# The square root of the q and k norms taken one cycle later, behind the next chunk's copy

**Profile.** One profiled execution on the slowest core, in us unless ns is written; L12 is line 12 of the kernel. 1 busy time (PEld: TensorE's weight loads), 2 busy tenths in 40 slices (PEclk: granted clock), 3 DMA queues, 4 the chain that ended last, 5 costly groups with the idle time before them and its releaser, 6 DMA issues. The chain is left out here.

```text
span 1499.6 us, 20655 instructions
## 1 busy us (share of the span) xinstructions
PE 1202.6 (80%) x5833; PEld 848.2 (57%) x5835; DVE 939.3 (63%) x1863; ACT 636.5 (42%) x1496; POOL 401.2 (27%) x363
## 2 busy tenths in 40 slices
PE   3649999988999997986749662505999999999993
PEld 2436777766777766875749660302555555555552
DVE  4677888857888874443523357510567778877774
ACT  1343333322333332322225532202667777777672
POOL 1531222201222211224664345462011212031302
PEclk9778999998999998995569875755699999999997
DMA  3001111100111103940346501344010111011100
GB/s 100 0 1 36 35 31 31 37 3 23 37 31 31 37 13 99 132 105 1 106 130 197 155 1 24 95 142 126 0 57 14 50 36 43 29 52 33 29 1 1
DMA packets 103844, 78.97 MB, mean 53 GB/s; under 512 B 24924, under 2 KB 93632, under 8 KB 103645
## 3 DMA queue, kind: packets, MB, share of 16 engines
q1 hardware_dynamic: 98684, 67.28, 18.0%
q0 software_dynamic: 5088, 10.83, 2.1%
HBM read 43.03 MB, written 23.17 MB: 44 GB/s over the span
## 5 line engine op out<-in xcount | busy, mean ns | idle before, releaser
L694 POOL TENSOR_TENSOR grad_h_hl<-grad_h,grad_h_hl 128x512 fp32r<-128x512 f32 x64 | 82.8, 1294 | 348.9 <-ACT grad_h_hl L673 348.9
L2298 PE MATMUL bank<-dyn_w,expert_hidden 128*128 x320 | 133.6, 501 | 0.0
L681 ACT CAST grad_r_hl<-bank 128x128 fp32r<-128x128 f32 x64 | 17.0, 266 | 221.2 <-PE bank L644 221.2
L2176 POOL DMA_INDIRECT out<-result,row_number x40 | 39.9, 998 | 196.3 <-DVE result L2428 187.2
L2414 DVE TENSOR_SCALAR softplus<-ctrl_b 128x1152 f32<-128x1152 f32 (+1 forms) x40 | 34.2, 855 | 80.2 <-ACT ctrl_b L2382 80.2
L636 PEld LDWEIGHTS bank<-grad_hT,theta_proj 128*128 128x128 f32 x512 | 68.4, 195 | 6.5 <-ACT grad_hT L676 0.8
L636 PE MATMUL bank<-grad_hT,theta_proj 128*128 128x128 f32 x512 | 69.0, 279 | 0.0
L1487 ACT ACTIVATE moe_hT<-bank,b_by_feature 128x128 f32<-128x128 f32 x156 | 44.5, 367 | 55.2 <-PE bank L1455 55.2
L703 DVE SCALAR_TENSOR_TENSOR grad_s<-grad_sig,bank 128x512 f32<-128x512 f32 x64 | 44.1, 688 | 37.3 <-ACT grad_sig L667 37.2
L617 PE MATMUL bank<-grad_dval,grad_k 128*128 128x512 f32 x128 | 65.5, 593 | 0.0
L619 PE MATMUL bank<-grad_dgate,grad_k 128*128 128x512 f32 x128 | 65.4, 592 | 0.0
(11 more groups left out here) (483 smaller groups left out, 3446.5 us busy)
## 6 DMA issues: line engine op xcount, KB each, us to landing
tile_w<-expert_w_rows SPq DMA_DIRECT2D x80, 128.0 KB, 2.4
tile_w1T<-w1T_rows SPq DMA_DIRECT2D x39, 256.0 KB, 3.3
grad_kT<-kT SPq DMA_DIRECT2D x66, 128.0 KB, 2.0
token_rows_sorted<-zeros SPq DMA_DIRECT2D x1, 5440.0 KB, 53.4
grad_k<-ktok SPq DMA_DIRECT2D x64, 64.0 KB, 1.8
w_natural<-L_ffn_w SPq DMA_DIRECT2D x16, 256.0 KB
token_rows<-token_rows_sorted SPq DMA_DIRECT2D x10, 288.0 KB, 5.7
sorted_in<-zeros SPq DMA_DIRECT2D x1, 2574.0 KB, 36.4
```

What stands on the lines that cost most here:

```text
L694: nc.gpsimd.tensor_tensor(hp[a][:, 1, :], h[a][:, :], hp[a][:, 0, :], ALU.subtract).then_inc(m["h_low"], 1)
L2176: pool.indirect_dma_start(out=rows, out_offset=bass.IndirectOffsetOnAxis(ap=ids[:, c * CT + t:c * CT + t + 1], axis=0), in_=xx[u][:, t * P ...
L2298: last = nc.tensor.matmul(cb[:, c0:CTRL], hp[u][:, s, cols], g.w2flat[:, at], start=False, stop=True)
```

**Old kernel.**

| what | value |
|---|---|
| median of 3 runs | 1501.97 us (1496.01 to 1505.78) |
| profiled execution, its own time | 1501.35 us |
| profiled execution, its span | 1499.6 us |
| mean granted clock of TensorE | 0.863 of full speed |
| TensorE busy (matmul) | 1202.6 us, 80% of the span |
| VectorE busy | 939.3 us, 63% |
| ScalarE busy | 636.5 us, 42% |
| GpSimd busy | 401.2 us, 27% |

**Reference program.**

```python
x = x + _L0_attn_ref(_layernorm(x, axis=-1), L0_attn_qkv_w, L0_attn_qkv_b, ...)

def _L0_attn_ref(x, qkv_w, qkv_b, qn_scale, qn_bias, kn_scale, kn_bias, ...):
    qkv = x @ qkv_w + qkv_b
    q, k, v = jnp.split(qkv, 3, axis=-1)
    q = q.reshape(Bx, SNx, HEADS, HD)
    k = k.reshape(Bx, SNx, HEADS, HD)
    q = q / (jnp.linalg.norm(q, axis=-1, keepdims=True) + 1e-06) * qn_scale + qn_bias
    k = k / (jnp.linalg.norm(k, axis=-1, keepdims=True) + 1e-06) * kn_scale + kn_bias
    ...
```

**Patch.** The square root moves from the end of a cycle to the place right behind the `xT` copy of the next cycle. Chunk `t - 1`'s root is now taken in cycle `t`, and the last chunk's in the drain, where it stands at the same point of ScalarE's order as before. Nothing is computed differently.

```diff
             @block.scalar
             def _(act):
+                def root(i, a):
+                    wait(act, ss_ready, i + 1)
+                    nc.scalar.activation(nrm[a][:, :], ss[a][:, :], ACT.Sqrt).then_inc(norm_ready, 1)
+
                 def front(i, a):
                     wait(act, xn_transposed, i + 1)
                     wait(act, v_done, i)
                     nc.scalar.copy(xT[:, :], k.bank[0][:, :]).then_inc(xT_copied, 1)
+                    if from_cycle(i, 1):
+                        root(i - 1, 1 - a)
                     wait(act, v_done, i + 1)
                     nc.scalar.activation(k.vT[:, bass.ds(i * SEQ, SEQ)], k.bank[3][:, :], ACT.Identity,
                                          bias=bv[:, 0:1]).then_inc(v_copied, 1)
                     wait(act, qk_copied, 2 * i + 2)
                     wait(act, ss_ready, i)
                     nc.scalar.activation(sq[:, :], flat(qk[a][:, :, :]), ACT.Square).then_inc(squared, 1)
-
-                def root(i, a):
-                    wait(act, ss_ready, i + 1)
-                    nc.scalar.activation(nrm[a][:, :], ss[a][:, :], ACT.Sqrt).then_inc(norm_ready, 1)
...
                     front(t, a)
                     if from_cycle(t, 2):
                         back(t - 2, a)
-                    root(t, a)
 
                 def drain():
+                    root(CHUNKS - 1, 1)
                     back(CHUNKS - 2, 0)
                     back(CHUNKS - 1, 1)
```

**After the run.** Run time went down by 1.2%.

| | before | after |
|---|---|---|
| median of 20 runs each | 1500.76 us (1489.91 to 1516.26) | 1482.91 us (1475.63 to 1497.96) |
| profiled execution, span | 1499.6 us | 1475.0 us |
| TensorE's mean granted clock | 0.863 | 0.873 |
| first copy of transposed rows to first weight load of the gradient stage | 92.78 us | 76.03 us |

The time falls by 17.9 us; the ratio is 0.9884 with a 95% interval of 0.9861 to 0.9907, so 14 to 21 us of 1501. The prediction was 10 us, with 1484 us as the lower end of its range.

The account below looks back on a forecast made before the run. In the qkv stage no engine was held to be full, a loop of waits from chunk to chunk set the time; 8.6 + 1.5 = 10.1 us off the path gave 1502 - 10 = 1492 us, range 1484 to 1500 us.

Parts of the forecast that it names:

- The place of the copy: qkv stage, ScalarE: the next chunk's copy of transposed rows, late only because of its place, gains 8.6 + 1.5 = 10.1 us.
- 10.0 us of waits: qkv stage, ScalarE: the square root waits for VectorE's reduction of the squares, eight waits, with the copy held behind it.
- 1.39 us for the last root: Drain of the qkv stage: the last root keeps 1.39 us of the 10.0 us, its place being as before; 8.6 us left.
- 0.22 us for each of seven roots: qkv stage, ScalarE: seven copies no longer have the root ahead of them, 0.22 us each, 1.5 us in all.
- The root costs nothing: qkv stage: the root goes where ScalarE waits for the v product, 40.5 us in eight waits, and costs nothing there.
- The clock: qkv stage, TensorE: q and k product took 2.60 or 3.77 us; all eight slow would eat up to 9.4 us.
- the way to a slower kernel: TensorE's clock in the qkv and gradient stages: time could end at 1506 us; chance of slower by over 1% 0.02.
- Other engines: qkv stage: whether another engine steps in; VectorE at chunk 2 just fits, in later chunks copies move by about 1 us.
- the tightest place: qkv stage, chunk 2: copy moves by about 3.0 us, VectorE, adding the bias, was idle 3.05 us; it just fits.
- always there in time: qkv stage: the transposes the copy needs are there earlier, so the copy is late only because of its place.

**Why the prediction was right about the place and wrong about the time.**

**The main cause.** The change takes 16.75 us off the qkv stage (92.78 to 76.03 us from the first copy of transposed rows to the first weight load of the gradient stage), and the medians 17.9 us off the kernel (1500.76 to 1482.91). About 10 us of it is the copy of the next chunk's transposed rows, which no longer stands behind ScalarE's wait for the sum of squares. About 7 us is TensorE's clock, granted at 0.85 over the stage in place of 0.76: TensorE no longer idles for 3.4 to 4.8 us ahead of seven of the eight products but for 2.2 us at most, and five of the eight take 1.99 us, where none did. Each has its run: with the copy made to wait for the sum again, the stage took 93.28 us; with the old order kept and TensorE filled with 19 products of zeros in each cycle behind the first, at a granted clock of 0.94, it took 85.80 us, 7.0 us less than before. From there to the change it is 9.8 us. The split is not exact: of the seven products behind the first chunk the filled kernel had all seven at 1.89 to 1.99 us, the changed one five.

**The place of the copy: right.** The prediction took 10.0 us of waits, less 1.39 us for the last root, plus 0.22 us for each of seven roots, 10.1 us. The gaps between ScalarE's former work and the seven copies add up to 10.31 us in the trace before; in the trace after they are gone, but for 0.61 us in which chunk 3's copy waits for its transposes. The root costs nothing that shows at its new place, as forecast: it waits 17.9 us there, in time in which ScalarE had nothing else to do, except in chunk 2's cycle. There the copy of v starts about 0.5 us late behind it, but the squares that follow wait for VectorE anyway.

**The clock: wrong in sign, and the step that failed.** The prediction took the products at the lengths of the trace before, and named the clock only as the way to a slower kernel, by up to 9.4 us if all eight ran slow. Of that there was little to lose: the eight took 27.4 us already, and eight of 3.78 us are 30.2. The rows it quoted, products of 2.60 and 3.77 us, had idle times of 4.12 and 4.00 us ahead of them, and it is such idle time that the change shortens. TensorE's idle time ahead of the eight products fell from 30.6 to 10.7 us, the granted clock over the stage rose from 0.76 to 0.85, and the eight products fell from 27.4 to 21.2 us, five of them to 1.99 us. The two that stayed slow behind the first chunk came after 3.10 and 2.85 us in which TensorE waited for GpSimd's rows ahead of the transposes; the others came after 1.76 us or less there. The product for v got shorter as well, 1.02 us behind six of the eight q and k products where it had taken 1.21 to 1.92 us, and it is on the path at the new place, because ScalarE's copy of v, squares and back copies now lead to the next copy. Over the seven cycles, from one copy to the next, the two products give 4.65 and 3.39 us, 8.0 us beside the 10.3 us of the gaps, of which 1.7 us were given back.

Of the eight products before none came down to 1.99 us (2.60 to 3.78 us), and seven of them came behind 3.4 to 4.8 us of idle time, in which TensorE waited for ScalarE's copy. With TensorE filled twice at the old place seven of eight took 1.89 to 1.99 us, behind 1.64 us of idle time at most, at a granted clock of 0.94. That filling TensorE raised the clock is what this run shows; how long an idle time it takes to make a product slow, no run shows.

**Other engines: nearly right.** The prediction looked for the tightest place in the cycle of chunk 2, where VectorE had 3.05 us of idle time and the copy was to move by 3.0 us, and said that it just fits. With the faster products the copy moved further, and it did not quite fit: the cycle of chunk 2 got shorter by 2.19 us where its gap and its shorter products add up to 3.71. Of these 1.5 us, 0.61 us is the wait of chunk 3's copy for its transposes, which the prediction held to be always there in time. The cycle of chunk 5 lost 0.5 us, in which the squares waited for VectorE. Together the stage gave back 1.7 us. VectorE now sets the pace, as the starts of its sums of squares (L507) in the changed kernel show:

```profile
42.29 1.21 DVE L507 TENSOR_REDUCE qk_ss<-qk_squares 128x128 f32<-128x1024 f32 x1
...
50.55 1.21 DVE L507 TENSOR_REDUCE qk_ss<-qk_squares 128x128 f32<-128x1024 f32 x1
...
59.06 1.21 DVE L507 TENSOR_REDUCE qk_ss<-qk_squares 128x128 f32<-128x1024 f32 x1
...
67.49 1.21 DVE L507 TENSOR_REDUCE qk_ss<-qk_squares 128x128 f32<-128x1024 f32 x1
...
76.00 1.21 DVE L507 TENSOR_REDUCE qk_ss<-qk_squares 128x128 f32<-128x1024 f32 x1
```

They are 8.3 to 8.5 us apart, whether the product of the cycle took 1.99 us or 3.7 to 3.8, and VectorE is busy for 63.37 of the stage's 76.03 us (59.90 of 92.78 before). Behind the first chunk it waits for the q and k product for under 1 us in all. It is busy for 3.5 us more than before with the same work: six of its small operations now run beside GpSimd's and take 0.54 to 1.16 us in place of 0.22 to 0.29, 4.4 us more in all. Each of them ends 0.08 to 0.15 us after an operation of GpSimd's, as here:

```profile
62.13 1.04 POOL L357 TENSOR_TENSOR xc<-x_res,mean 128x512 f32 x1
62.16 1.09 DVE L484 TENSOR_SCALAR qk_inv<-qk_norm 128x128 f32<-128x128 f32 x1
```

Before, all operations of this kind took 0.22 to 0.29 us in the cycles, and only one in the drain was as long. So a part of VectorE's pace seems to be this overlap; no run moved it away.

**What stays open.** A kernel with the new place and a clock held low was not run. That the place alone is worth 10 us with slow products rests on the gaps of the trace and on two cycles of the changed kernel whose product stayed slow: they took 9.21 and 9.00 us, where the same cycles took 10.66 and 10.91 us with the old wait put back; less what the v and q, k products differ there, 1.0 and 1.2 us remain for the place (1.05 and 1.43 by the gaps). With one filling of TensorE at either place (ten products of zeros at the old, six at the new) the stage took 89.77 and 75.35 us, 14.4 us apart, with q and k products that differ by 2.4 us: the place may be worth more than 10 us there. Nor is it measured what the clock is worth at the new place, where VectorE's pace can hide a slow product.

**What to carry to other kernels.**

When a change removes TensorE's idle time ahead of a burst of products (here 30.6 us down to 10.7), price the burst itself again (here 27.4 us down to 21.2): look at the granted clock and at the same matmuls where they ran fast, and count the clock as a possible gain and not only as a risk. A wait stands in an engine's program order for all that comes behind it; an instruction whose inputs are long there can go ahead of it, and the gap between the end of the engine's former work and that instruction is a first estimate of what that is worth (10.3 us here, against 9.8 us between the filled old order and the change). Then ask which engine is the next one to be full, since it can cap the sum of both gains: here VectorE, one sum of squares every 8.3 to 8.5 us.

**What the runs showed of the hardware.**

- The same eight fp32 matmuls (128x128 weights, 256 columns) took 1.99 us in some cycles and 3.78 us in others of one stage of one execution of the changed kernel, 1.9 times as long; over such a cycle (chunk 4 and chunk 3) the granted clock was 1.00 and 0.73.
- It mattered how TensorE was filled. Ten products of zeros (2.3 us) ahead of the transposes, with 1.2 to 3.6 us of idle time left ahead of the q and k product, left four of the seven filled chunks' products at 3.4 to 3.8 us (granted clock of the stage 0.85); with nine more right ahead of the product, all seven took 1.89 to 1.99 us (0.94). Whether the number of the products or their place did it was not tried apart, and the idle time right ahead did not sort them alone: a product behind 2.78 us of it took 1.99 us, one behind 2.69 us took 3.40.
- A VectorE operation on 128x128 elements that took 0.21 or 0.22 us in other cycles took 0.54 to 1.10 us in five cycles where a GpSimd operation ran beside it, and ended 0.08 to 0.09 us behind that one. That it was held up by GpSimd is read from these times.
- The granted clock of the window over the first cycle reads 1.00 in the trace after, in the row below (window, length, busy us and counts by engine, then the clock), but that cycle's product took 3.78 us. The length of a known matmul was the safer sign.

```profile
19.34:26.95 7.61, 5.84 (x14) 3.79 (x14) 1.38 (x2) 2.12 (x4) 3.07 (x3) 1.00 0.00 1
```
